# Two chunks of a convolution from one matmul and four VectorE operations, no transfer of constant ones in the last stage, and another order of instructions

## What was changed

In chunks 1 and 3 the input projection of x is one matmul with the plain weights. VectorE multiplies it by one tap, adds the three shifted products with the other taps, and ScalarE applies the bias and SiLU in place. The steps that read the result wait for that ScalarE operation. Chunks 0 and 2 keep the four matmuls. The four taps become four more columns of the stage's weights. In stage 7 the transfer that filled partitions 96 to 127 of the last four blocks' shares with ones is gone, and GpSimd's product for these blocks runs on 96 partitions. `TURNS`, the order of the steps of all engines and chunks, is another one throughout; the durations in `PARTS`, from which banks are allotted, change in one entry.

```diff
+SHIFTED = (1, 3)
...
-    "0.in": ("P3.58 A.68", "P.87 V2.85 A.68")
+    "0.in": ("P3.58 A.68", "P.87 V2.85 A.68", "P.87 V2.85 A.68")
...
-    "ew": "D1.5"
+    "ew": "D3.2"
...
+def first_in(c):
+    return 2 if c in SHIFTED else 0
...
     if s == 0:
         add("0.n")
-        add("0.in", 0, ("0.n", 0), ("0.w", 0, PREP))
-        add("0.bc", 0, ("0.in", 0))
-        add("0.dt", 0, ("0.in", 0), ("0.f", 0, PREP))
+        add("0.in", first_in(c), ("0.n", 0), *([] if c in SHIFTED else [("0.w", 0, PREP)]))
+        add("0.bc", 0, ("0.in", first_in(c)))
+        add("0.dt", 0, ("0.in", first_in(c)), ("0.f", 0, PREP))
...
 TURNS = {
-    ("0.n", 0, 0): (7, 10, 13, 17, 21), ("0.in", 0, 0): (27, 34, 65, 76, 94), ...
-    ("0.n", 0, 1): (11, 14, 16, 25, 40), ("0.in", 0, 1): (108, 134, 221, 235, 304), ...
+    ("0.n", 0, 0): (7, 10, 12, 17, 21), ("0.in", 0, 0): (27, 41, 71, 83, 92), ...
+    ("0.n", 0, 1): (13, 15, 18, 24, 28), ("0.in", 0, 1): (32, 44, 89, 225, 234, 262), ...
...
+        def convolved(c):
+            return after("zc", "0.in", c, 2) if c in SHIFTED else emptied(u("b", "0.in", c, 0))
...
                 elif name == "ew":
                     on.wait_ge(*emptied(u("T", f"{s}.wt", c)))
                     w = rws[ROUTED.index(s) * NC + c]
-                    if s == 7:
-                        ones = cf[0, cmap["one"][0]:cmap["one"][0] + 128]
-                        e.dma_start(shares_at(s, c)[96:128, 4096:6144].rearrange("p (m t) -> p m t", m=16),
-                                    ones.unsqueeze(0).unsqueeze(0).to_broadcast([32, 16, 128])).then_inc(d_one[c], 16)
...
                     if n:
-                        mm(ps[:, :], wt(0, "win")[:, 128:256], s0(c, 1)).then_inc(full[b.i], 1)
+                        half = 128 * (n == 1)
+                        mm(ps[:, :], wt(0, "win")[:, half:half + 128], s0(c, 1)).then_inc(full[b.i], 1)
                         continue
...
                 elif name == "0.bc":
-                    on.wait_ge(*emptied(u("b", "0.in", c, 0)))
+                    on.wait_ge(*convolved(c))
...
                 elif name == "0.dt":
...
-                    on.wait_ge(*emptied(u("b", "0.in", c, 0)))
+                    on.wait_ge(*convolved(c))
...
-                        act(s0(c, 7), s0(c, 7), ACT.Silu, bias=wt(0, "czb")).then_inc(has["zc"], 1)
+                        act(s0(c, 7 if n == 1 else 6), s0(c, 7 if n == 1 else 6), ACT.Silu, bias=wt(0, "czb" if n == 1 else "cxb")).then_inc(has["zc"], 1)
...
                 elif name == "0.in":
-                    b = u("b", name, c, 1)
-                    z3, o3 = bank[b.i][:, :].rearrange("p (b l) -> p b l", b=2), s0(c, 7).rearrange("p (b l) -> p b l", b=2)
-                    on.wait_ge(*filled(b))
-                    own(ts(s0(c, 7), bank[b.i][:, :], wt(0, "tz")[:, 1:2], None, ALU.mult))
+                    b, to, taps = u("b", name, c, n), s0(c, 7 if n == 1 else 6), wt(0, "tz" if n == 1 else "tx")
+                    z3, o3 = bank[b.i][:, :].rearrange("p (b l) -> p b l", b=2), to.rearrange("p (b l) -> p b l", b=2)
+                    on.wait_ge(*filled(b))
+                    own(ts(to, bank[b.i][:, :], taps[:, 1:2], None, ALU.mult))
                     for k in (0, 2, 3):
                         lo, hi = max(0, 1 - k), 256 - max(0, k - 1)
                         on.wait_ge(*own.last())
-                        ins = stt(o3[:, :, lo:hi], z3[:, :, lo + k - 1:hi + k - 1], wt(0, "tz")[:, k:k + 1], o3[:, :, lo:hi], ALU.mult, ALU.add)
+                        ins = stt(o3[:, :, lo:hi], z3[:, :, lo + k - 1:hi + k - 1], taps[:, k:k + 1], o3[:, :, lo:hi], ALU.mult, ALU.add)
...
                     if piece(k) == 4:
-                        on.wait_ge(d_one[c], 16)
+                        h, w = h[0:96, :], w[0:96, :]
```

More of the change, by code:

```diff
@@ L25 @@
     [("sel", 512), ("wout", 256), ("w1", 512), ("b1", 4), ("w2", 512), ("b2", 128),
-     ("lng", 1), ("lnb", 1), ("cxb", 1), ("czb", 1), ("tz", 4), ("dtb", 1), ("dp", 1), ("ln2g", 1), ("ln2b", 1),
+     ("lng", 1), ("lnb", 1), ("cxb", 1), ("czb", 1), ("tz", 4), ("tx", 4), ("dtb", 1), ("dp", 1), ("ln2g", 1), ("ln2b", 1),
      ("alog", 16), ("win", 256), ("xbc", 256), ("xdt", 128), ("dtw", 128), ("tap", 512)],
@@ L377 @@
 TURNS = {
[34 rows of a table removed]
-        1398, 1403), ("0.w", 0, PREP): (6,), ("0.a", 0, PREP): (9, 12, 19), ("0.f", 0, PREP): (15, 20), ("0.b", 0, PREP): (26,
-        37), ("4.l", 0, PREP): (81, 128, 270, 212), ("4.k", 0, PREP): (107,), ("4.a", 0, PREP): (165, 184, 151, 167, 298, 310,
-        233, 247), ("4.g", 0, PREP): (207, 214, 181, 189, 361, 373, 276, 280), ("4.st", 0, PREP): (244, 194, 375, 309), ("1.n", 1,
[50 rows of a table removed]
-        1824, 1828, 1835, 1845), ("1.e", 1, 3): (1854,), ("f", 1, 3): (1858, 1863, 1868, 1874, 1878), ("1.a", 1, PREP): (90, 95,
[23 rows of a table removed]
-        PREP): (396, 414, 422, 425, 431, 448, 467, 478), ("3.b", 3, PREP): (400, 403), ("4.qk", 4, 0): (1314, 1319, 1298, 1304,
[46 rows of a table removed]
-        2584, 2586), ("load", 4, PREP): (1235,), ("4.c", 4, PREP): (1302,), ("4.b", 4, PREP): (1322, 1325), ("5.r", 5, 0): (1972,
[15 rows of a table removed]
-        ("5.e", 5, 3): (2891,), ("f", 5, 3): (2893, 2898, 2901, 2907, -2909), ("load", 5, PREP): (1882,), ("6.p", 6, 0): (2630,
[53 rows of a table removed]
-        3598, 3614, 3636, 3650, 3658), ("6.e", 6, 3): (3661,), ("f", 6, 3): (3662, 3665, 3668, 3671, 3674), ("load", 6, PREP):
-        (2587,), ("6.a", 6, PREP): (2611,), ("6.b2", 6, PREP): (2732, 2752), ("7.r", 7, 0): (3702, 3706, 3710, 3711), ("7.up", 7,
[21 rows of a table removed]
-        3943), ("7.e", 7, 3): (3947,), ("g", 7, 3): (3948, 3949, 3950), ("load", 7, PREP): (2912,)}
[34 rows of a table added]
+        (1392, 1397, 1404, 1408), ("0.w", 0, PREP): (6,), ("0.a", 0, PREP): (9, 11, 14), ("0.f", 0, PREP): (16, 20), ("0.b", 0,
+        PREP): (23, 35), ("4.l", 0, PREP): (99, 144, 286, 242), ("4.k", 0, PREP): (121,), ("4.a", 0, PREP): (159, 173, 196, 211,
+        358, 367, 268, 291), ("4.g", 0, PREP): (202, 207, 223, 227, 371, 385, 300, 303), ("4.st", 0, PREP): (271, 229, 388, 304),
[50 rows of a table added]
+        1819, 1822, 1835, 1839, 1845), ("1.e", 1, 3): (1855,), ("f", 1, 3): (1858, 1863, 1867, 1873, -1875), ("1.a", 1, PREP):
[22 rows of a table added]
+        2038), ("3.x", 3, 3): (2044,), ("3.o", 3, 3): (2055, 2064), ("f", 3, 3): (2066, 2069, 2072, 2078, 2081), ("3.p", 3, PREP):
+        (395, 407, 413, 414, 425, 448, 459, 463), ("3.b", 3, PREP): (397, 400), ("4.qk", 4, 0): (1309, 1320, 1307, 1323, 1298,
[46 rows of a table added]
+        -2586), ("load", 4, PREP): (1240,), ("4.c", 4, PREP): (1288,), ("4.b", 4, PREP): (1312, 1325), ("5.r", 5, 0): (1980, 1984,
[15 rows of a table added]
+        ("5.e", 5, 3): (2901,), ("f", 5, 3): (2903, 2908, 2911, 2918, 2920), ("load", 5, PREP): (1879,), ("6.p", 6, 0): (2625,
[53 rows of a table added]
+        3595, 3626, 3632, 3646, 3660), ("6.e", 6, 3): (3662,), ("f", 6, 3): (3663, 3668, 3669, 3672, -3676), ("load", 6, PREP):
+        (2587,), ("6.a", 6, PREP): (2611,), ("6.b2", 6, PREP): (2737, 2744), ("7.r", 7, 0): (3701, 3704, 3706, 3721), ("7.up", 7,
[21 rows of a table added]
+        3945), ("7.e", 7, 3): (3949,), ("g", 7, 3): (3950, 3951, 3952), ("load", 7, PREP): (2923,)}
@@ L816, in network @@
         d_c, d_c2, d_late, d_cb, d_out, a_mat = sem("d_c"), sem("d_c2"), sem("d_late"), sem("d_cb"), sem("d_out"), sem("a_mat")
-        d_ew, d_one = [sem(f"d_ew{c}") for c in range(NC)], [sem(f"d_one{c}") for c in range(NC)]
+        d_ew = [sem(f"d_ew{c}") for c in range(NC)]
         d_er = [[sem(f"d_er{c}_{k}") for k in range(5)] for c in range(NC)]
@@ L2599, in lay_out @@
                 "czb": cols(L("conv_z_b")), "dtb": cols(L("dt_proj_b")), "dp": cols(L("Dp")),
-                "ln2g": cols(L("ln2_g")), "ln2b": cols(L("ln2_b")), "tap": np.tile(L("conv_x_w")[:, 0, :].T.reshape(1, 512), (128, 1)), "tz": L("conv_z_w")[:, 0, :],
+                "ln2g": cols(L("ln2_g")), "ln2b": cols(L("ln2_b")), "tap": np.tile(L("conv_x_w")[:, 0, :].T.reshape(1, 512), (128, 1)), "tz": L("conv_z_w")[:, 0, :], "tx": L("conv_x_w")[:, 0, :],
                 "alog": L("A_log").reshape(16, 8, 16).transpose(2, 1, 0).reshape(128, 16), "win": L("in_proj_w").T,
```

## The program it belongs to

```python
def _mixer(x, ...):                                   # stage 0
    xz = jnp.einsum('bld,ed->ble', x, in_proj_w)
    xs, zs = jnp.split(xz, 2, axis=-1)
    xc = silu(_dwconv_same(swapaxes(xs, 1, 2), conv_x_w, conv_x_b))   # width 4, per channel
    zc = silu(_dwconv_same(swapaxes(zs, 1, 2), conv_z_w, conv_z_b))
    u = jnp.swapaxes(xc, 1, 2)
    x_dbl = jnp.einsum('bld,ed->ble', u, x_proj_w)
    dt, Bm, Cm = jnp.split(x_dbl, ...)
    delta = softplus(jnp.einsum('blr,dr->bld', dt, dt_proj_w) + dt_proj_b)
    ...                                               # scan over 16 states, output projection

def _L3_ffn_ref(x, gate_w, wg, wu, wd, swg, swu, swd):   # stage 7
    topw, topi = jax.lax.top_k(softmax(xf @ gate_w.T), 2)
    wdense = zeros.at[arange(T)[:, None], topi].set(topw / (topw.sum(-1) + 1e-20))
    eo = einsum('eti,eih->eth', silu(xf @ wg) * (xf @ wu), wd)       # 8 experts, width 176
    y = einsum('te,eth->th', wdense, eo)
    return y + silu(xf @ swg) * (xf @ swu) @ swd                     # shared experts, width 352
```

## The kernel as it stood

| | |
|---|---|
| time, median of 3 runs | 1337.57 us (1336.19 to 1339.32) |
| the profiled execution | 1338.56 us, span 1336.8 us |
| TensorE matmul | 1272.4 us, 95% of the span |
| TensorE weight load | 893.6 us, 67% |
| VectorE | 926.0 us, 69% |
| ScalarE | 910.6 us, 68% |
| GpSimd | 775.5 us, 58% |
| mean granted TensorE clock | 0.972 of full speed |

### Its profile

One profiled execution on the slowest core, in us unless ns is written; L12 is line 12 of the kernel. 1 busy time (PEld: TensorE's weight loads), 2 busy tenths in 40 slices (PEclk: granted clock), 3 DMA queues, 4 the chain that ended last, 5 costly groups with the idle time before them and its releaser, 6 DMA issues. The chain is left out here.

```text
span 1336.8 us, 25958 instructions
## 1 busy us (share of the span) xinstructions
PE 1272.4 (95%) x8634; PEld 893.6 (67%) x8634; DVE 926.0 (69%) x3619; ACT 910.6 (68%) x2511; POOL 775.5 (58%) x851
## 2 busy tenths in 40 slices
PE   8799788999988999999999999999999999998987
PEld 4255356667744776677776776777887868765655
DVE  5878998868768788767565454886787687653234
ACT  6758799877576889856877576476587568753221
POOL 1888986668447767565666655447335425341534
PEclk9669899999999999999999999999999999999999
DMA  8743000110061000110200101110200030006030
GB/s 285 194 140 82 9 1 2 57 57 2 1 195 33 1 1 2 57 72 1 64 2 15 51 2 67 64 64 1 84 1 1 1 96 1 1 1 164 27 103 24
DMA packets 28485, 67.81 MB, mean 51 GB/s; under 512 B 3008, under 2 KB 9920, under 8 KB 27584
## 3 DMA queue, kind: packets, MB, share of 16 engines
q1 hardware_dynamic: 28352, 66.15, 16.2%
HBM read 62.79 MB, written 3.34 MB: 49 GB/s over the span
## 5 line engine op out<-in xcount | busy, mean ns | idle before, releaser
L1672 ACT ACTIVATE arena<-arena 128x256 f32<-128x256 f32 (+3 forms) x804 | 355.9, 447 | 41.0 <-DVE arena L2196 22.3
L1672 ACT ACTIVATE arena<-bank 128x512 f32<-128x512 f32 (+3 forms) x344 | 185.4, 568 | 216.3 <-PE bank L1220 155.6
L1220 PE MATMUL bank<-XT,W 128*128 128x512 f32 (+1 forms) x720 | 287.9, 532 | 0.2 <-DVE arena L2196 0.2
L1220 PEld LDWEIGHTS bank<-W,arena 128*128 128x128 f32 x1888 | 235.3, 196 | 49.3 <-issue 32.9
L2517 POOL TENSOR_TENSOR arena<-arena 128x512 f32<-128x512 f32 (+1 forms) x108 | 170.3, 1592 | 148.8 <-DMA arena<-rws 57.5
L1220 PE MATMUL bank<-W,arena 128*128 128x128 f32 (+1 forms) x1888 | 245.1, 281 | 10.2 <-POOL arena L2517 10.2
L1220 PE MATMUL bank<-arena 128*32 128x256 f32 (+8 forms) x2864 | 222.0, 334 | 8.4 <-DVE arena L2208 3.6
L2569 POOL TENSOR_TENSOR arena<-arena 128x256 f32<-128x256 f32 x192 | 119.0, 620 | 181.0 <-DVE arena L2202 180.5
L1220 PEld LDWEIGHTS bank<-arena 128*32 128x32 f32 (+4 forms) x2864 | 147.3, 151 | 87.1 <-issue 54.0
L2570 POOL TENSOR_TENSOR arena<-arena 128x512 f32<-128x512 f32 x192 | 200.7, 1045 | 0.0
L1224 PE MATMUL bank<-CF,arena 128*128 128x128 f32 x1312 | 182.4, 278 | 10.0 <-ACT arena L1672 4.9
(11 more groups left out here) (153 smaller groups left out, 1686.4 us busy)
## 6 DMA issues: line engine op xcount, KB each, us to landing
arena<-rws SPq DMA_DIRECT2D x44, 512.0 KB, 6.3
arena<-rep SPq DMA_DIRECT2D x62, 256.0 KB, 5.7
arena<-rws SPq DMA_DIRECT2D x8, 384.0 KB, 5.5
W<-w SPq DMA_DIRECT2D x1, 2692.0 KB, 9.4
W<-w SPq DMA_DIRECT2D x1, 2316.0 KB, 8.5
W<-w SPq DMA_DIRECT2D x1, 2124.0 KB, 8.6
XT<-wkq SPq DMA_DIRECT2D x4, 512.0 KB, 6.1
W<-w SPq DMA_DIRECT2D x1, 2005.0 KB, 15.0
```

What stands on the lines that cost most here:

```text
L1220: return e.matmul(o, lhsT, rhs, start=start, stop=stop, skip_group_check=True)
L1672: return e.activation(o, a, func, **kw)
```

## Measured

The edit hardly moved the run time (-0.46%).

The changed kernel takes 1334.99 us (median of 20 runs, 1330.18 to 1339.33), the kernel before 1342.03 us in the 20 runs beside it: ratio 0.9954, 95% interval 0.9939 to 0.997. The change saves about 7 us by the medians. The profiled executions were spans of 1336.8 us before and 1327.7 us after, 9.1 us apart.

What follows compares the result with a forecast made beforehand. The prediction took TensorE to bound the kernel, with waits deciding the start and the last 137 us. It summed 2.6 + 1.5 = 4.1 us less, for 1333.5 us, with a range of 1327 to 1340.5 us.

Steps and rivals of the forecast that it cites:

- chunk 3's convolution: Chunk 3, after 300 us, where TensorE is well filled: three matmuls of 0.855 us removed, 2.6 us less, counted in full.
- the tail: Last 137 us: without the 256 KB transfer of ones ahead of the router's shares, waits shrink by about 1.5 us.
- the order of turns: All engines: the new order moves every instruction; its effect could not be read and only set the range's width.
- The 12.2 us gap: Tail, on the chain behind the last router's 3.5 us writing of shares; TensorE waited 10.2 us for GpSimd's products.
- Chunk 1, counted as nothing: Chunk 1, at about 100 us: VectorE is as much a limit as TensorE, so its removed matmuls gain nothing.
- The rival for slower: VectorE's 3.0 us delays chunk 1's state chain, new order lengthens gaps at start and tail: 1342 us; chance of slower 0.17.

## Afterwards

### Why the prediction was right in its time and wrong in its terms

The main cause of the measured outcome is that the transfer of ones is gone. Taken out of the kernel before, with nothing else changed but the products that go with it, on 96 partitions, it makes the time 1327.15 us, ratio 0.9892 (0.9866 to 0.9918). Put back into the changed kernel, the transfer leaves a ratio of 0.999 (0.997 to 1.0009), no gain that is clear of the measurement. The changed kernel itself stands at 0.9954 (0.9939 to 0.997): the other two parts of the change spoil 0.6% of what that one part brings.

**The total.** The forecast was 1333.5 us, 4.1 us less than 1337.57 us, as 2.6 us from chunk 3's convolution and 1.5 us from the tail, the last 137 us. Measured were 1334.99 us against 1342.03 us. Direction and range were right, but luck had a part in it twice. The sum came out near only because its errors had opposite signs: the tail was far too small, and the convolution and the order of turns cost where they were counted as a gain or as nothing. And the forecast time started from 1337.57 us, the median of three runs, where 20 runs gave 1342.03 us; what was forecast as 4.1 us less was 7.0 us less.

**The term that was too small: the tail.** The prediction gave 1.5 us to the transfer of ones, as a share of bytes. Taking it out alone gains 14.9 us by the medians and 11.6 us between the profiled spans, of which 10.2 us are TensorE's idle time from 1200 us on (17.6 to 7.4 us). The trace of the kernel before held it. The four writes of the shares stand behind the ones in SyncE's queue, and the first read of the shares waits until they have landed: for the last router 6.0 us from the last write to the first read with the ones, 0.9 us without. The 12.2 us gap that the prediction saw on the chain, up to a product of GpSimd, holds the rest of this wait and the reads behind it. The transfer is also slow for its size. In the kernel before, these two windows lie within it (columns: window, length, PE, PEld, DVE, ACT, POOL, clock, DMA share, GB/s):

```profile
1282.00:1284.00 2.00, 2.00 (x6) 0.86 (x5) 0.53 (x1) 0.60 (x1) 0.00 (x0) 1.00 0.31 44
1284.00:1286.00 2.00, 2.00 (x6) 0.95 (x5) 1.45 (x3) 0.60 (x1) 1.27 (x1) 1.00 0.28 43
```

At 43 or 44 GB/s its 256 KB need 6 us, though the DMA engines are under a third busy. In the kernel without the ones the DMA engines moved 399 GB/s in a 2 us window of the reads:

```profile
1286.00:1288.00 2.00, 2.00 (x6) 0.85 (x5) 0.68 (x1) 0.60 (x1) 0.13 (x1) 1.00 1.01 399
```

So the delay is a latency, met three times in the tail (from last write to first read 6.2, 9.0 and 6.0 us with the ones, 0.9, 4.2 and 0.9 us without), and not the share of bytes that the prediction priced. The Trainium skill's page "DMA: Bandwidth & Descriptors", in "Queues, rings and completion order", states that a semaphore increment lands only after every earlier write from the same DMA engine; by that rule a small write behind a slow transfer is not seen as done until that transfer is. The trace agrees: the last router's transfer of ones was issued at 1280.29 us and landed 7.7 us later (the last column below), at about 1288.0 us, and the first read started at 1288.25 us.

```profile
arena<-cf SPq DMA_DIRECT2D x1, 256.0 KB, 7.7
```

No run here tells this from writes that only stood in line behind the transfer's bytes.

**Where it stands, and that it stands at all.** With the same transfer issued behind the last blocks' reads, and nothing else changed in the kernel before, the first read again follows the writes by 0.9 us, yet the ratio is only 0.9958 (0.9943 to 0.9972). SyncE then needs 6.07 us to issue four reads behind it, where it needed 2.03 us without the ones, and TensorE still waits 4.8 us for GpSimd's products. The place ahead of the writes is part of the cost; what is left goes with the transfer's presence in the queue. How it acts there was not tried. That the products run on 96 partitions can hardly be part of it: one takes 1.27 us on 96 partitions as on 128.

**The step that failed: chunk 3's convolution "in full".** The prediction took chunk 3's three removed matmuls, 2.6 us, off the time, since TensorE was well filled there. The mean of a 100 us window (94.25 us busy) hid the place. With the convolution alone changed, the ratio is 1.0014 (0.9999 to 1.0029), and between 350 us and 400 us TensorE is busy for 40.4 us instead of 44.6 us. It stands still for 5.30 us, until VectorE's last multiply-add has ended and ScalarE has applied SiLU, where it stood still for 0.67 us with four matmuls and ScalarE's step behind them. The next matmuls need the convolution's result, and the way to it is now longer: 6.4 us from the first matmul of the convolution to them (367.97 to 374.40 us) instead of 4.4 us (366.75 to 371.12 us). The durations alone would add only about 0.4 us (one matmul and four VectorE operations, 0.86 + 3.0 us, for four matmuls, 3.4 us). The rest is mainly 1.5 us in which VectorE still did other operations that stood first in its order. The stall costs clock as well: TensorE had stood still since 369.1 us, and from 372 us to 378 us the granted clock was 0.50, where it was 1.00 in the kernel before. The first pair of matmul records behind the stall took 2.07 us instead of 1.12 us. Over the whole kernel TensorE's busy time fell by 2.6 us (1272.4 to 1269.8 us), not by the 5.1 us of six matmuls, and its idle time rose by 6.3 us (64.4 to 70.7 us).

The new order shortens the stall but does not turn the convolution into a gain. In the changed kernel TensorE waits 1.94 us at this place:

```profile
377.59 4.45 PE L1226 MATMUL bank<-arena,W 128*128 128x512 f32 x6 [1.94 <-ACT arena L1679]
```

With four matmuls again the changed kernel has the ratio 0.9931 (0.9907 to 0.9955), no worse than its 0.9954.

**Chunk 1, counted as nothing.** The prediction expected no gain from its three matmuls, as VectorE was as much a limit there as TensorE. This was near. With the convolution alone, TensorE's idle time in the first 200 us is 3.1 us more than before (31.8 and 28.8 us), about what the three matmuls save.

**The order of turns, left unread.** It was given no sign, only width, and it has two. Alone it brings the ratio 0.9983 (0.9971 to 0.9995), since it hides part of the wait behind the ones: 4.1 us instead of 10.2 us. Against this stand 47.3 us of idle time before 400 us instead of 39.1 us. Once the ones are gone there is nothing to hide, and the order costs: the kernel without the ones has the ratio 0.9892 (0.9866 to 0.9918) in the old order and 0.9931 (0.9907 to 0.9955) in the new one, both with four matmuls. The two intervals overlap a little, so the size of this cost is less sure than its sign. Of the 7.9 us between their profiled spans (1325.2 and 1333.1 us) 4.4 us are idle time before 400 us (39.8 and 44.3 us). Another 2.8 us are matmul time for the same matmuls; the granted clock of the first 200 us is 0.81 instead of 0.85. Which turns do this was not tried, and stays open.

**The rival for slower.** It said that VectorE's chain would delay chunk 1's states while the new order left longer gaps at the start and in the tail. The gaps at the start did grow (39.1 to 44.4 us of idle time before 400 us), and the new order alone is enough for that (47.3 us). The gaps in the tail closed, and that outweighed them.

### What to carry to other kernels

Before pricing a removed transfer by its bytes, look at what stands behind it in its queue: if a small write that an engine waits for comes next, the transfer's whole duration can count. A matmul removed from a busy engine is worth its time only where its result is not the next thing that engine needs. Ask how long the new way to that result is, with the operations that stand first on the engines along it, and look at the waits around the very place, not at the mean of a window. A change of several parts is best timed part by part: here one part alone (0.9892) beats all three together (0.9954).

### What the runs showed of the hardware that was not expected

A transfer that repeats one row of 512 bytes, 512 times, into 32 partitions ran at 43 to 44 GB/s with the DMA engines 28% to 31% busy, and held up four writes of 4 KB issued behind it by about 5 us. In the same stage, during the repeated reads of the shares with rows of 2 and 4 KB, the DMA engines moved 399 GB/s. Whether the small rows, the one source address or the 32 partitions make it slow was not tried.

The granted clock at the start differs between the two orders. In the changed kernel TensorE was busy for 8.08 us of the ten from 90 us to 100 us, and had a granted clock of 0.61 in the next ten, a mix of its two levels of 1.2 and 2.4 GHz; in the kernel before it was busy for 9.75 us of the same ten, and the clock was 1.00 in the next. The changed kernel first, then the kernel before:

```profile
90.00:100.00 10.00, 8.08 (x31) 2.52 (x30) 9.05 (x11) 6.66 (x8) 7.05 (x4) 0.83 0.97 261
100.00:110.00 10.00, 9.04 (x34) 4.37 (x36) 2.67 (x4) 8.86 (x11) 10.00 (x6) 0.61 0.24 76
```

```profile
90.00:100.00 10.00, 9.75 (x46) 4.61 (x43) 9.89 (x13) 5.91 (x12) 9.92 (x8) 0.83 1.05 290
100.00:110.00 10.00, 10.00 (x55) 4.45 (x54) 7.83 (x10) 8.96 (x13) 9.71 (x6) 1.00 0.65 172
```
